# Sparse attention's threshold search: three best eights ahead of a flag's branch, and the largest scores moved from VectorE to GpSimd

## The chip, the core and the metric

One core of a Trainium2 chip runs the whole program. The metric is the device time of one execution in microseconds (us); less is better. Engines are named as in the profile: PE is TensorE, DVE is VectorE, ACT is ScalarE, POOL is GpSimd, SP issues DMAs.

## What is computed

Two transformer layers over 8 batches of 512 tokens, 128 channels. The change touches only the second layer's attention, which keeps for every query the 51 largest of 512 scores and sets the others to zero before the softmax:

```python
scores = jnp.einsum('bhqd,bhkd->bhqk', Q, K) / np.sqrt(d)      # 16 heads, d = 8
k_keep = int(s * (1.0 - SPARSITY))                             # 51 of 512
vals, idx = jax.lax.top_k(scores, k_keep)
sparse = jnp.zeros(...).at[rows, idx].set(vals)
attn = jax.nn.softmax(sparse, axis=-1)
out = jnp.einsum('bhqk,bhkd->bhqd', attn, V)
```

## The kernel before

`search_attention` handles the 8 x 16 batch-heads in 32 groups of four heads; a group has 16 tiles of 128 queries by 512 keys. For every query it looks for a threshold by counting: ScalarE counts in three rounds how many scores lie over a guess (L1333, and L1337 for the last round), GpSimd corrects the guess in between (`update`, L1090). The last few candidates are found as the eight largest below the guess: GpSimd multiplies scores and signs into `work` (a *product*, `under`, L1088, 128 x 512), VectorE takes its eight largest (an *eight*, L1397). With the count and the eight, VectorE picks the threshold of rank 51 (L1517 to L1524). Queries whose count is still too far off are collected in one extra row tile (`score_v`, L1183, L1458), counted once more and solved with an eight of its own (L1508). Queries that fail there too raise a flag; a tile with a flag is solved exactly in `take_out` (L1399).

The engines run as five programs of their own, in step by semaphores. Each goes through the groups with `emit(g, r, batch)`, where r = g mod 4; the loop body has four groups. Several groups are in flight: in step g, VectorE copies the scores of group g out of PSUM (*copy*, L1383), picks the thresholds of group g-2, and makes the *masks* (L1467) that drop keys below the threshold, for group g-3 or g-4 (16 slots each step). TensorE's order in a slot is: scores of a tile (L1253), the mask's matmul (L1272), then the exponent's two (L1281, L1282), and values (L1238, L1241) after every fourth; ScalarE takes the exponential of each (L1353) between its counts. Every slot's mask matmul waits for VectorE's mask before it (`s_mk`).

VectorE's step g, for a group with all stages: the mask of slot 0; the *head*: the flags from PSUM (L1494) and their maximum (L1495), `largest`, the largest score of each query plus its head's mean (L1501), the eight of the extra row (L1508), the load of the maximum into a register (L1509) and the branch (L1510). Behind it `middle` stands twice, with and without the flags' cases; each has eight, copy and mask in turn for slots 1 to 12:

```python
any_flag = dve.value_load(flags[0:1, 0:1], min_val=0, max_val=2 * P)
with dve.If(any_flag > 0):
    middle(g, r, batch, True)
with dve.Else():
    middle(g, r, batch, False)
```

Then comes the *tail*: `pick`, `thr`, the copy of the extra row's scores (L1458), `thr_plain` (L1527), `thr_all` (L1529), the two columns of `stat` (L1533, the threshold; L1535, the clipped and negated largest), and four short operations that split `stat` in three bf16 parts (L1542 to L1548). TensorE turns these, SP's DMAs place them as rows of the mask matmuls of a later step. ScalarE reads the second column of `stat` for `floor` (L1364) in slot 15.

GpSimd's step has, around the change: products 8 to 15 of the older group and 0 of the newer, `choose` (L1121, from the last counts to the selection of the extra row and its level), products 1 and 2, `join` (L1157, which waits for VectorE's `q_sel`, L1451), an `update`, products 3 to 5, an `update`, `close` (L1165, which waits for the extra row's count and ends with `fail`, from which TensorE makes the flags, L1259), the extra row's product (L1183), products 6 and 7. `wait_own` makes an engine wait for its own earlier results.

Of the kernel before, what the change touches and what calls it, by code (L numbers as in the profile page):

```python
# [7 lines left out]
ALU = mybir.AluOpType  # L8
# [265 lines left out]
def wait(eng, sem, value):  # L274


    if not (isinstance(value, int) and value <= 0):
        eng.wait_ge(sem, value)
# [565 lines left out]
def search_attention(nc, m, a):  # L844
# [13 lines left out]
    with ExitStack() as c:  # L858
# [53 lines left out]
        thr_all = sb("thr_all", [P, TILES])  # L912
# [28 lines left out]
        LAG = 1  # L941
        HALF = 64 + ROWS
        OLD, NEW = 42, 11
# [65 lines left out]
        with nc.Block() as blk:  # L1009
# [51 lines left out]
            def _(pool):  # L1061
# [4 lines left out]
                def emit(g, r, batch):  # L1066
# [4 lines left out]
                    def did(ins, s_=None):  # L1071
                        if s_ is None:
                            n[0] += 1
                            ins.then_inc(s_po, 1)
                        else:
                            ins.then_inc(s_, 1)
# [44 lines left out]
                    def choose():  # L1121

                        wait(pool, s_cnt, COUNTS * g)
                        wait(pool, s_sp, g - 2)
# [29 lines left out]
                        did(pool.tensor_scalar(low[:, par, :], nt[:, par, :], 0.0, None, ALU.is_ge))  # L1154
                        did(pool.tensor_scalar(ext[:, par, 0:TILES, 0], nt[:, par, :], -1.0, None, ALU.mult))
# [9 lines left out]
                    def close():  # L1165
# [11 lines left out]
                        did(pool.tensor_tensor(solved[:, par, :], sel[:, :], ok_v[:, 0:1].to_broadcast([P, TILES]), ALU.mult))  # L1177
                        wait_own()
                        did(pool.tensor_scalar(plain[:, par, :], solved[:, par, :], -1.0, 1.0, ALU.mult, ALU.add))
                        wait_own()  # L1180
                        did(pool.tensor_tensor(fail[:, par, :], wide[:, :], plain[:, par, :], ALU.mult), s_cfin)
# [187 lines left out]
            def _(dve):  # L1369
# [15 lines left out]

                def middle(g, r, batch, general):
# [5 lines left out]

                    def eight(j):

                        wait(dve, s_wk, TILES * (g - 2) + j + 1)
                        carry()
                        dve.max(ext[:, q, j, 1:9], work[:, j % 8, :]).then_inc(s_fin, 1)  # L1397
# [29 lines left out]
                    for s in range(1, 13):  # L1427
                        for _ in range(FINALS[s]):
                            eight(tile)
# [39 lines left out]
                def emit(g, r, batch):  # L1469
# [13 lines left out]
                    if finals(g):  # L1483
# [6 lines left out]
                        def wait_own():  # L1490
                            wait(dve, s_sel, 11 * (g - 2) + n[0])
# [5 lines left out]
                        wait_own()  # L1497
                        for k in range(2):
                            wait(dve, s_cf[k], TILES // 2 * (g - 1))
                        at = (r - 2) % QUADS * TILES  # L1500
                        did(dve.tensor_tensor(largest[:, :], rmax[:, q, :], m.mean[:, batch(2), at:at + TILES], ALU.add))  # L1501
                        wait_own()
# [5 lines left out]
                        dve.max(ext[:, q, TILES, 1:9], score_v[:, :]).then_inc(s_fin, 1)  # L1508
                        any_flag = dve.value_load(flags[0:1, 0:1], min_val=0, max_val=2 * P)  # L1509
                        with dve.If(any_flag > 0):  # L1510
                            middle(g, r, batch, True)
                        with dve.Else():
# [16 lines left out]
                        did(dve.scalar_tensor_tensor(thr_all[:, :], solved[:, q, :], thr[:, TILES:], thr_plain[:, :], ALU.mult, ALU.add))  # L1529
                        wait_own()  # L1530
                        st, sr = stat[:, q, :, :, :], stat_rest[:, :, :, :]
                        wait(dve, s_fl, g - 3)
                        dve.tensor_scalar(stat[:, q, :, :, 0].rearrange("p t i -> p i t"), thr_all[:, :].rearrange("p (i t) -> p i t", t=TB),  # L1533
                                          -0.5, None, ALU.mult).then_inc(s_sel, 1)
                        dve.tensor_scalar(stat[:, q, :, :, 1].rearrange("p t i -> p i t"), largest[:, :].rearrange("p (i t) -> p i t", t=TB),  # L1535
                                          0.0, -1.0, ALU.max, ALU.mult).then_inc(s_sel, 1)
                        n[0] += 2
# [760 lines left out]
```

## Time and profile before

| | us |
|---|---|
| median of 3 runs | 3785.1 |
| lowest, highest | 3782.34, 3807.63 |
| the profiled execution | 3788.73 |
| its span | 3786.9 |
| busy: PE, DVE, ACT, POOL | 2863.0, 2358.1, 2118.6, 1160.6 |

The span is the time from the first to the last instruction of one execution that the hardware profiler took; its own time is 1.8 us longer. The search is the stretch from about 1,100 to 2,920 us. Times in rows are counted from the start of the span. What stands in brackets behind a row is the idle time of the engine ahead of it and what ended it; "issue" means that no wait is seen. Instructions of the sequencer (loads of registers, semaphores, branches) are not counted as busy.

### The profile page before, as it was taken

What the parts mean: (1) busy time and instruction counts of PE and PEld (TensorE: products, weight loads), DVE (VectorE), ACT (ScalarE), POOL (GpSimd) and SP (SyncE); (2) the same over time, 40 slices, a digit from 0 to 9 for tenths busy, and PEclk for the clock granted to TensorE, in tenths of its full rate; (3) what the DMA queues carried; (4) which work ended last, traced back from release to release, by engine and by line L of the source; (5) the groups of instructions that cost most, each with busy time, mean ns of one, the idle gap of its engine ahead of it and who ended that gap; (6) DMA issues with size and microseconds to landing.
All of it is one profiled execution on the core that took longest, in us unless ns stands there. A gap on an engine that the chain in (4) does not pass through costs nothing. (4 is left out here: it accounts for less than half of the span.)

```text
span 3786.9 us, 66963 instructions
## 1 busy us (share of the span) xinstructions
PE 2863.0 (76%) x16367; PEld 1178.5 (31%) x16367; DVE 2358.1 (62%) x5178; ACT 2118.6 (56%) x4614; POOL 1160.6 (31%) x2620
## 2 busy tenths in 40 slices
PE   6888877997734775777777778777777747888878
PEld 4665655775510111111111111111111421222234
DVE  3454553334536777777787777778776425777745
ACT  2444432332358775778777787777773223666620
POOL 0000000001017664666656666665663010000000
PEclk8888888998655665655555655665566655999987
DMA  2000000000731100000100100100100062111100
GB/s 55 2 2 2 2 2 23 1 0 4 227 116 30 31 26 22 26 24 27 31 21 26 31 20 26 31 26 21 31 22 16 1 195 68 50 49 42 45 9 23
DMA packets 132826, 133.44 MB, mean 35 GB/s; under 512 B 16872, under 2 KB 115464, under 8 KB 132432
## 3 DMA queue, kind: packets, MB, share of 16 engines
q1 hardware_dynamic: 132432, 129.49, 11.9%
q14 instruction: 306, 2.51, 0.2%
q8 instruction: 88, 1.44, 0.2%
HBM read 73.73 MB, written 54.53 MB: 34 GB/s over the span
## 5 line engine op out<-in xcount | busy, mean ns | idle before, releaser
L1333 ACT ACTIVATE se_junk<-se_score,se_nt 128x512 bf16<-128x512 f32 x1024 | 725.9, 713 | 111.9 <-DVE se_score L1383 54.3
L1088 POOL TENSOR_TENSOR se_work<-se_side,se_score 128x512 f32<-128x512 bf16 x512 | 588.5, 1164 | 228.7 <-DVE se_ext L1397 189.6
L1353 ACT ACTIVATE se_w<-se_h_p 128x512 f32<-128x512 f32 x512 | 300.9, 588 | 396.0 <-PE se_h_p L1282 395.6
L1272 PE MATMUL se_g_p<-se_stack_q,se_stack_k 54*128 54x512 bf16 x512 | 289.0, 564 | 304.0 <-DVE se_drop L1467 299.3
L1467 DVE TENSOR_SCALAR se_drop<-se_g_p 128x512 bf16<-128x512 f32 x512 | 352.3, 688 | 162.3 <-PE se_g_p L1272 156.5
L1383 DVE TENSOR_SCALAR_CACHE_REDUCE se_score<-se_cb 128x512 f32<-128x512 f32 x512 | 346.9, 679 | 161.6 <-PE se_cb L1253 154.2
L1397 DVE MAX8 se_ext<-se_work 128x8 f32<-128x512 f32 x512 | 351.2, 687 | 96.7 <-issue 96.7
L1787 DVE TENSOR_REDUCE dn_stat<-dn_s_p 128x1 f32<-128x512 f32 x512 | 324.4, 684 | 132.9 <-PE dn_s_p L1729 129.6
L1337 ACT ACTIVATE se_side<-se_score,se_level 128x512 bf16<-128x512 f32 x512 | 362.4, 713 | 3.5 <-POOL se_level L1110 2.5
L1281 PE MATMUL se_h_p<-se_drop,se_neg_i 128*128 128x512 bf16 x512 | 291.3, 569 | 63.7 <-ACT se_w L1353 62.9
L1767 ACT ACTIVATE dn_e<-dn_h_p 128x1024 f32<-128x1024 f32 x256 | 252.5, 1023 | 149.8 <-PE dn_h_p L1720 146.4
L1253 PE MATMUL se_cb<-se_score_k,se_score_q 48*128 48x512 bf16 x512 | 275.6, 585 | 70.2 <-DVE se_score L1383 37.3
L1282 PE MATMUL se_h_p<-se_stack_q,se_stack_k 54*128 54x512 bf16 x512 | 288.7, 564 | 0.0
L1729 PE MATMUL dn_s_p<-dn_stack_k,dn_stack_q 48*128 48x512 bf16 x512 | 194.6, 417 | 94.0 <-DVE dn_stat L1787 57.3
L1238 PE MATMUL se_u_p<-se_w,se_vq 128*32 128x512 f32 x1024 | 246.5, 1056 | 0.7 <-ACT se_w L1353 0.7
L1272 PEld LDWEIGHTS se_g_p<-se_stack_q,se_stack_k 54*128 54x128 bf16 x512 | 53.0, 104 | 526.8 <-DVE se_drop L1467 445.1
L1955 POOL COPY li_hs<-h2T 128x512 f32<-128x512 f32 (+1 forms) x8 | 4.9, 622 | 643.4 <-POOLq L2207 544.8
L1333 ACT ACTIVATION_READ_ACCUMULATOR se_junk<-se_score,se_nt 128x1 f32 x1024 | 196.7, 192 | 0.0
L1708 PE MATMUL dn_u_p<-dn_e,dn_vq 128*32 128x512 f32 x1024 | 147.7, 651 | 6.7 <-ACT dn_e L1767 6.7
L1281 PEld LDWEIGHTS se_h_p<-se_drop,se_neg_i 128*128 128x128 bf16 x512 | 52.7, 103 | 317.3 <-ACT se_w L1353 175.5
L2049 ACT ACTIVATE ge_act<-ge_up_p 128x1024 f32<-128x1024 f32 x64 | 65.5, 1024 | 147.5 <-PE ge_up_p L2005 147.4
L2147 DVE SCALAR_TENSOR_TENSOR ge_acc<-ge_out_p,ge_share,ge_acc 128x128 f32<-128x128 f32 x224 | 64.7, 344 | 117.0 <-PE ge_out_p L2018 117.0
(346 smaller groups left out, 4949.3 us busy)
## 6 DMA issues: line engine op xcount, KB each, us to landing
parts<-ps_part SPq DMA_DIRECT2D x144, 128.0 KB, 2.3
se_stack_k<-parts SPq DMA_DIRECT2D x128, 96.0 KB, 2.6
parts<-pd_part SPq DMA_DIRECT2D x96, 128.0 KB, 2.4
v_store<-ps_v SPq DMA_DIRECT2D x8, 1024.0 KB, 4.5
se_vq<-v_store SPq DMA_DIRECT2D x32, 256.0 KB, 2.7
v_store<-pd_v SPq DMA_DIRECT2D x8, 1024.0 KB, 4.9
dn_vq<-v_store SPq DMA_DIRECT2D x32, 256.0 KB, 2.6
se_score_q<-parts SPq DMA_DIRECT2D x64, 96.0 KB, 2.3
```

The costliest lines, as they stand in the source:

```text
L1088: pool.tensor_tensor(work[:, j % 8, :], side[:, j, :], score[:, (r - back) % 2, j, :], ALU.mult).then_inc(s_wk, 1)
L1253: pe.matmul(cb[:, tile % 2, :], score_q[rows_of(i), r % 2, i // 2, t * P:(t + 1) * P], score_k[rows_of(i), r % 2, i // 2, :], start=True, ...
L1272: pe.matmul(g_p[:, :], stack_k[rows_of(i, STAT), q, SIDE_MASK, i // 2, at], stack_q[rows_of(i, STAT), q, i // 2, :], start=True, stop=True ...
L1281: pe.matmul(h_p[:, :], neg_i[:, :], drop[:, ch % 2, i, :], start=True, stop=False)
L1282: pe.matmul(h_p[:, :], stack_k[rows_of(i, STAT), q, SIDE_EXP, i // 2, at], stack_q[rows_of(i, STAT), q, i // 2, :], start=False, stop=True ...
L1333: act.activation(junk[:, n % 2, :], score[:, p, col, :], ACT.Sign, bias=nt[:, p, col:col + 1], accum_out=cs[:, p, rnd, col:col + 1]).then_ ...
L1337: act.activation(side[:, col, :], score[:, p, col, :], ACT.Sign, bias=level[:, p, col:col + 1], scale=-1.0, accum_out=cs[:, p, rnd, col:co ...
L1353: act.activation(w[:, ch % 2, i, :], h_p[:, :], ACT.Exp).then_inc(s_exp, 1)
L1383: dve.tensor_scalar(score[:, p, j, :], cb[:, j % 2, :], 1.0, LOW, ALU.mult, ALU.max, accum_out=rmax[:, p, j:j + 1]).then_inc(s_cf[j % 2], 1)
L1397: dve.max(ext[:, q, j, 1:9], work[:, j % 8, :]).then_inc(s_fin, 1)
L1467: dve.tensor_scalar(drop[:, ch % 2, i, :], g_p[:, :], 0.0, None, ALU.is_lt).then_inc(s_mk, 1)
L1787: dve.tensor_reduce(stat[:, r % 2, t, i:i + 1], s_p[:, n % 2, :], AX.X, ALU.max, negate=True).then_inc(s_max[n % 2], 1)
```

## The change

- VectorE takes the eights of tiles 0, 1 and 2 between the eight of the extra row and the flag's load, ahead of the branch; `middle` starts its own eights at tile 3.
- `largest` and the second column of `stat` are made by GpSimd at the end of `choose`, one step earlier. GpSimd waits there for the copies (`s_cf`) and for ScalarE's `floor` (`s_fl`).
- VectorE's `thr_all` and first column of `stat` become one operation; for it GpSimd's `close` stores `solved` and `plain` with the factor -0.5, and computes `fail` as a difference.

```diff
+        AHEAD = 3
...
 def choose():
     wait(pool, s_cnt, COUNTS * g)
+    for k in range(2):
+        wait(pool, s_cf[k], TILES // 2 * g)
...
     did(pool.tensor_scalar(low[:, par, :], nt[:, par, :], 0.0, None, ALU.is_ge))
+    at = (r - 1) % QUADS * TILES
+    did(pool.tensor_tensor(largest[:, :], rmax[:, par, :], m.mean[:, batch(1), at:at + TILES], ALU.add))
+    wait(pool, s_fl, g - 2)
+    wait_own()
+    did(pool.tensor_scalar(stat[:, par, :, :, 1].rearrange("p t i -> p i t"),
+                           largest[:, :].rearrange("p (i t) -> p i t", t=TB), 0.0, -1.0, ALU.max, ALU.mult))
     did(pool.tensor_scalar(ext[:, par, 0:TILES, 0], nt[:, par, :], -1.0, None, ALU.mult))
...
 def close():
...
-    did(pool.tensor_tensor(solved[:, par, :], sel[:, :], ok_v[:, 0:1].to_broadcast([P, TILES]), ALU.mult))
-    wait_own()
-    did(pool.tensor_scalar(plain[:, par, :], solved[:, par, :], -1.0, 1.0, ALU.mult, ALU.add))
-    wait_own()
-    did(pool.tensor_tensor(fail[:, par, :], wide[:, :], plain[:, par, :], ALU.mult), s_cfin)
+    did(pool.tensor_tensor(picked[:, :], sel[:, :], ok_v[:, 0:1].to_broadcast([P, TILES]), ALU.mult))
+    wait_own()
+    did(pool.tensor_scalar(solved[:, par, :], picked[:, :], -0.5, None, ALU.mult))
+    did(pool.tensor_scalar(plain[:, par, :], picked[:, :], 0.5, -0.5, ALU.mult, ALU.add))
+    wait_own()
+    did(pool.tensor_tensor(fail[:, par, :], wide[:, :], picked[:, :], ALU.subtract), s_cfin)
...
 middle(g, r, batch, general):
-    eight(tile)
+    if tile >= AHEAD:
+        eight(g, q, tile)
...
 emit(g, r, batch):
     released(dve, g, "flag")
-    wait_own()
     for k in range(2):
         wait(dve, s_cf[k], TILES // 2 * (g - 1))
-    at = (r - 2) % QUADS * TILES
-    did(dve.tensor_tensor(largest[:, :], rmax[:, q, :], m.mean[:, batch(2), at:at + TILES], ALU.add))
-    wait_own()
...
     dve.max(ext[:, q, TILES, 1:9], score_v[:, :]).then_inc(s_fin, 1)
+    for j in range(AHEAD):
+        eight(g, q, j)
     any_flag = dve.value_load(flags[0:1, 0:1], min_val=0, max_val=2 * P)
...
     did(dve.tensor_tensor(thr_plain[:, :], thr[:, 0:TILES], plain[:, q, :], ALU.mult))
     wait_own()
-    did(dve.scalar_tensor_tensor(thr_all[:, :], solved[:, q, :], thr[:, TILES:], thr_plain[:, :], ALU.mult, ALU.add))
-    wait_own()
...
-    dve.tensor_scalar(stat[...0], thr_all[...], -0.5, None, ALU.mult).then_inc(s_sel, 1)
-    dve.tensor_scalar(stat[...1], largest[...], 0.0, -1.0, ALU.max, ALU.mult).then_inc(s_sel, 1)
+    did(dve.scalar_tensor_tensor(stat[...0], by_head(solved[:, q, :]), thr[:, TILES:],
+                                 by_head(thr_plain[:, :]), ALU.mult, ALU.add))
```

## Rows read from the trace of the kernel before

**Rows 1.** Windows view: us, busy time of each engine, PEclk, DMA share, GB/s.
```profile
1599.90:1654.44 54.54, 41.20 (x139) 9.42 (x138) 41.91 (x93) 43.25 (x116) 34.79 (x81) 0.63 0.09 27
```

**Rows 2.** Timeline of VectorE: start us, us, engine line op, out<-in, [idle before <-releaser].
```profile
1599.98 0.15 DVE L1495 TENSOR_REDUCE se_flags<-se_db 1x1 int32<-1x16 f32 x1
1600.53 1.17 DVE L1501 TENSOR_TENSOR se_largest<-se_rmax,mean 128x16 f32<-128x16 f32 x1 [0.40 <-DVE se_flags L1495]
1601.99 0.69 DVE L1508 MAX8 se_ext<-se_score_v 128x8 f32<-128x512 f32 x1 [0.29 <-DVE se_largest L1501]
1605.59 0.69 DVE L1397 MAX8 se_ext<-se_work 128x8 f32<-128x512 f32 x1 [2.91 <-issue]
...
1606.80 0.69 DVE L1467 TENSOR_SCALAR se_drop<-se_g_p 128x512 bf16<-128x512 f32 x1
```

**Rows 3.** Timeline of TensorE and VectorE behind that mask.
```profile
1607.54 0.61 PE L1272 MATMUL se_g_p<-se_stack_q,se_stack_k 54*128 54x512 bf16 x1 [3.58 <-DVE se_drop L1467]
...
1612.30 0.60 PE L1272 MATMUL se_g_p<-se_stack_q,se_stack_k 54*128 54x512 bf16 x1
1612.94 0.69 DVE L1467 TENSOR_SCALAR se_drop<-se_g_p 128x512 bf16<-128x512 f32 x1 [1.22 <-PE se_g_p L1272]
```

**Rows 4.** Timeline of GpSimd beside the head.
```profile
1599.38 2.29 POOL L1088 TENSOR_TENSOR se_work<-se_side,se_score 128x512 f32<-128x512 bf16 x2
```

**Rows 5.** Source view of line 1501: xcount: duration ns min/median/max, first and last start us.
```profile
L1501 DVE TENSOR_TENSOR se_largest<-se_rmax,mean x32: 405/1166/1174, 1152.9 to 2881.8; 128x16 f32<-128x16 f32 x32
```

**Rows 6.** Timeline of VectorE in the last group.
```profile
2881.60 0.15 DVE L1495 TENSOR_REDUCE se_flags<-se_db 1x1 int32<-1x16 f32 x1
...
2882.47 0.69 DVE L1508 MAX8 se_ext<-se_score_v 128x8 f32<-128x512 f32 x1 [0.28 <-DVE se_largest L1501]
```

**Rows 7.** Source view of line 1377, 1605.3 to 1606.0 us.
```profile
L1377 DVEq EVENT_SEMAPHORE  x2: 21/21/21, 1605.5 to 1605.7; - x2
```

**Rows 8.** Source view of line 1431, 1443.4 to 1445 us.
```profile
L1431 DVEq TENSOR_LOAD <-se_flags x1: 300/300/300, 1443.8 to 1443.8; - x1
```

**Rows 9.** Timeline of VectorE around that load.
```profile
1444.57 0.69 DVE L1397 MAX8 se_ext<-se_work 128x8 f32<-128x512 f32 x1
```

**Rows 10.** Timeline of VectorE behind the branch, two other groups.
```profile
1934.27 0.69 DVE L1397 MAX8 se_ext<-se_work 128x8 f32<-128x512 f32 x1 [0.24 <-issue]
...
1661.36 0.70 DVE L1397 MAX8 se_ext<-se_work 128x8 f32<-128x512 f32 x1 [4.13 <-issue]
```

**Rows 11.** Timeline of the tail, VectorE and GpSimd.
```profile
1587.60 0.85 DVE L1527 TENSOR_TENSOR se_thr_plain<-se_thr,se_plain 128x16 f32<-128x16 f32 x1
1588.48 1.09 DVE L1529 SCALAR_TENSOR_TENSOR se_thr_all<-se_solved,se_thr,se_thr_plain 128x16 f32<-128x16 f32 x1
1589.61 1.09 DVE L1533 TENSOR_SCALAR se_stat<-se_thr_all 128x16 f32<-128x16 f32 x1
...
1590.81 0.20 DVE L1542 CAST se_stat_part<-se_stat 128x32 bf16<-128x32 f32 x1
...
1587.25 3.41 POOL L1088 TENSOR_TENSOR se_work<-se_side,se_score 128x512 f32<-128x512 bf16 x3
```

**Rows 12.** Timeline of the tail in the first group, VectorE and GpSimd.
```profile
1188.46 1.03 DVE L1542 CAST se_stat_part<-se_stat 128x32 bf16<-128x32 f32 x1
...
1187.15 3.41 POOL L1088 TENSOR_TENSOR se_work<-se_side,se_score 128x512 f32<-128x512 bf16 x3
```

**Rows 13.** Timeline of GpSimd at the end of `choose`.
```profile
1578.48 0.27 POOL L1154 TENSOR_SCALAR se_low<-se_nt 128x16 f32<-128x16 f32 x1
1578.71 0.28 POOL L1155 TENSOR_SCALAR se_ext<-se_nt 128x16 f32<-128x16 f32 x1
```

**Rows 14.** Timeline of GpSimd in `close`.
```profile
1597.69 0.21 POOL L1179 TENSOR_SCALAR se_plain<-se_solved 128x16 f32<-128x16 f32 x1 [0.20 <-POOL se_solved L1177]
1598.09 0.22 POOL L1181 TENSOR_TENSOR se_fail<-se_wide,se_plain 128x16 f32<-128x16 f32 x1 [0.18 <-POOL se_plain L1179]
```

**Rows 15.** Waits, 1430 to 2800 us: us in total, times, longest us.
```profile
POOL se_q_sel L1161 <- DVE se_q_sel L1451: 45.3, 24, 11.1
```

More of the change, by code:

```diff
@@ L911, in search_attention @@
         thr_plain = sb("thr_plain", [P, TILES])
-        thr_all = sb("thr_all", [P, TILES])
         largest = sb("largest", [P, TILES])
@@ L941, in search_attention @@
         LAG = 1
+        AHEAD = 3
         HALF = 64 + ROWS
-        OLD, NEW = 42, 11
+        OLD, NEW = 45, 11
         order = ["flag", "F0", "F1", "T"]
@@ L1384, in copy, with eight @@
                                       accum_out=rmax[:, p, j:j + 1]).then_inc(s_cf[j % 2], 1)
+                def eight(g, q, j):
+                    wait(dve, s_wk, TILES * (g - 2) + j + 1)
+                    carry()
+                    dve.max(ext[:, q, j, 1:9], work[:, j % 8, :]).then_inc(s_fin, 1)
                 def middle(g, r, batch, general):
@@ L1391, in middle @@
                     base = (TILES + 1) * (g - 2)
[L1393 to L1397, printed above, removed]
                     def take_out(j):
@@ L1490, in wait_own @@
                         def wait_own():
-                            wait(dve, s_sel, 11 * (g - 2) + n[0])
+                            wait(dve, s_sel, 8 * (g - 2) + n[0])
                         o = used(dve, g, "flag")
@@ L1528, in emit @@
                         wait_own()
-                        did(dve.scalar_tensor_tensor(thr_all[:, :], solved[:, q, :], thr[:, TILES:], thr_plain[:, :], ALU.mult, ALU.add))
-                        wait_own()
                         st, sr = stat[:, q, :, :, :], stat_rest[:, :, :, :]
+                        by_head = lambda x: x.rearrange("p (i t) -> p i t", t=TB)
                         wait(dve, s_fl, g - 3)
[L1533 to L1537, printed above, removed]
+                        did(dve.scalar_tensor_tensor(stat[:, q, :, :, 0].rearrange("p t i -> p i t"), by_head(solved[:, q, :]), thr[:, TILES:],
+                                                     by_head(thr_plain[:, :]), ALU.mult, ALU.add))
                         wait_own()
```

## The prediction

> **What bounds the kernel now.** I read the page's engine table first: no engine is near its limit. The slices put the search stage at about 1,100 to 2,920 us, and the page's chain of waits only follows the last stage, so it doesn't help here. Next came the windows view of one group of the search: of 54.54 us TensorE is busy 41.2, VectorE 41.9, ScalarE 43.3, GpSimd 34.8 [rows 1]. All idle for over 11 us, so the group is bound by a chain that passes from engine to engine. I followed that chain in the timelines, engine by engine.
>
> It begins with VectorE's head of a group. The flags' maximum is taken at 1599.98; `largest` then takes 1.17 us for 16 elements a partition; the best eight of the extra row begins at 1601.99; the register load of the flag and the branch follow, and the first best eight behind the branch begins only at 1605.59, with VectorE idle for 2.91 us. One copy and then the mask (L1467) follow at 1606.80 [rows 2]. TensorE has idled 3.58 us for that mask; its next column of work ends in the matmul at 1612.30, for which VectorE in turn waits 1.22 us [rows 3]. From there the chain goes through VectorE, ScalarE's exponentials, TensorE, the tail of thresholds on VectorE, and GpSimd's `close`, whose flags open the next head. So time taken out of head, tail or `close` should leave the group's period.
>
> **The change part by part.**
>
> *`largest` leaves the head.* It starts 0.55 us after the maximum and ends as GpSimd's products end: 1599.38 + 2.29 = 1601.67, against 1600.53 + 1.17 = 1601.70 [rows 2, 4]. Its 32 instances run from 405 to 1174 ns with the median at 1166 [rows 5], so in nearly all groups it is held by a product. Before the change the extra row's eight starts 2.01 us after the maximum [rows 2]; in the last group, where `largest` is not held, 0.87 us [rows 6]. Without it, it can't start later than 0.87, nor earlier than the 0.55 at which `largest` itself was issued. The same waits remain, so I take 0.81, close to the row of the last group: 1.20 us earlier, with 1.14 and 1.46 as bounds.
>
> *Three eights stand ahead of the load.* They cost no engine time more, but each must be issued first. The two counting events on both sides of one eight lie 0.2 us apart (1605.5 and 1605.7) [rows 7]; I take 0.22 for an eight, 0.66 for three, bounds 0.45 and 0.75. So the load comes 1.20 - 0.66 = 0.54 us earlier. It need not wait for the eights to run: in a group that takes the long branch, a load runs at 1443.8 while the eight issued before it only starts at 1444.57 [rows 8, 9]. Four eights of 0.6 us from start to start end some 2.4 us after the first, inside what load and branch take: VectorE idles 2.91 us there [rows 2], against 0.24 in a group that does not jump [rows 10].
> The gap itself stays, since the branch still jumps. The Trainium skill says the same of a taken branch that leaves the fetched window: the target's page must come by DMA first (Runtime: NRT & Kernel Launch, Instruction fetch mechanics). By that rule the gap depends on where code lies, so it can also grow (a rival below); the trace shows the gap, not the place.
>
> *Behind the branch.* Now the copy comes first instead of an eight: from the first instruction to the mask 0.6 us instead of 1.21 (1605.59 to 1606.80 [rows 2]). The mask thus comes 0.54 + 0.60 = 1.14 us earlier. The other two eights that left give nothing more: TensorE works without a pause from 1607.54 to 1612.90, and VectorE's next mask waits for that [rows 3]. Bounds for the head: 0 (the load waits after all until the third eight starts) and 1.46 - 0.45 + 0.60 = 1.61.
>
> *The tail.* Four operations of VectorE stand at 1587.60, 1588.48, 1589.61 and 1590.81; the first three take 0.85, 1.09 and 1.09 us, and three products of GpSimd run from 1587.25 to 1590.66 [rows 11]. Each ends as a product ends. The change makes two of three (`thr_all` goes into `stat`) and drops the short second `stat`. It looks like a gain of 1.1 to 1.4 us. But the cast that comes next would now begin inside the third product, and the one cast that did so took 1030 ns, while its products ran from 1187.15 to 1190.56 [rows 12]; free of one it takes 0.20 [rows 11]. So the cast ends with the third product, at about 1590.70 instead of 1591.01: 0.31 us. Bounds: 0.2 and 1.4 (a cast that slips through).
> The Trainium skill speaks against the larger gain too: a cast from SBUF to SBUF counts among the instructions that need the port pair which GpSimd holds for its whole instruction (SBUF — State Buffer, Practical consequences). By the rule the tail gives 0.31, without it 1.4; one instance of before agrees with it.
> The products keep their place relative to the tail, as both follow VectorE's `q_sel`.
>
> *GpSimd.* In `choose` two operations and a wait for the first are added. One of 16 elements takes 0.28 from one tensor [rows 13] and 0.22 from two, and a dependent one waits 0.18 [rows 14]: 0.22 + 0.18 + 0.28 = 0.68 us. Behind them stand two products and `join`, which waits for VectorE's `q_sel`: 45.3 us in 24 waits, one of them of 11.1, so 1.5 us each for the others [rows 15]. The 0.68 is hidden there; uncovered it would cost itself, as `join` opens the way to the tail. The added waits cost nothing: the copies ended before the counts that `choose` already waits for, and `floor` of two groups back precedes those counts in ScalarE's order. In `close` the middle step becomes two operations without a wait in between. Two such neighbours start 0.23 apart (1578.48, 1578.71) [rows 13], dependent ones 0.40 (1597.69, 1598.09) [rows 14]. The order before has two dependent steps behind the first operation, the new one the same two and one neighbour: some 0.20 us more, bounds 0.15 and 0.30. No DMA is moved, and SP's queue has nothing new in it.
>
> *Sum.* Per group 1.14 + 0.31 - 0.20 = 1.25 us. It counts for the 28 groups that run with all stages filled; three of them take the long branch, where the copy behind it comes earlier by about the same. 28 x 1.25 = 35.0, and some 1.4 us for two groups each at start and end, most of whose `largest` are not held: 36.4 us. The profiled execution took 3788.7 us (span 3786.9); 3788.7 - 36.4 = 3752.3. It lies 3.6 us above the median of the runs, 3785.1, from which the sum would give 3748.7. I forecast 3750. 1% of this kernel, about what a measurement can tell from no change, is 37.9 us, so the border is at 3747.2, in the middle of my own range, 3738 to 3762.
>
> **The rivals.**
> *More than the sum.* If the cast slips through, or the head gains its 1.61, or the shorter idle of TensorE speeds up its work, the group gains 1.1 us more or so: 28 x 1.1 = 31, 3720. For it speaks that no engine is full [rows 1]; against it the held cast and TensorE's own stretch of 5.4 us.
> *The branch takes the eights back.* If load or fetch waits for the queued eights, the head gives 0, and 28 x (0.31 - 0.20) = 3 us remain: 3786. Against it speaks the load that ran ahead [rows 8, 9].
> *A longer fetch.* In every fourth group VectorE idles 4.13 us behind the branch instead of 2.91 [rows 10, 2]. If the moved code puts the other three in that place, 21 groups lose up to 1.2, more likely half of it as some fall back: 15 to 25 us, 3770. Nothing in the trace says where the code will lie.
> *Slower: `join` comes late.* The two new operations on GpSimd write with a stride, and if they wait for VectorE or are slow, `join` passes `q_sel`, and products, tail and `close` move back by the excess. It costs from 1.5 us on, takes the whole gain from 1.5 + 1.25 = 2.75, and makes the kernel slower by over 1% from 2.75 + 1.35 = 4.1 us, 3788.7 + 28 x 1.35 = 3826 and above; at 3.2 us it would be 28 x 0.45 = 13 us slower, 3801. Against it: all 16-element operations there take 0.2 to 0.3 us, and two full products with the wait would be 2.5.
>
> **How the numbers follow.** Forecast 3750: 0.50, of which 0.22 below the border. More than the sum, 3720: 0.22. Eights taken back, 3786: 0.10. Longer fetch, 3770: 0.12. `join` late: 0.06, 0.04 of it over 1% slower. Faster 0.22 + 0.22 = 0.44, slower 0.04, within 1% 0.52. A range of 3720 to 3786 leaves out the late `join` and half of the higher gain, 0.17.
>
> **What would show it.** In the changed profile the extra row's eight should start 0.8 us after the maximum, three eights run while VectorE was idle, and the mask behind the branch come 5.7 us after the maximum, instead of 6.8 [rows 2]. In the tail the cast should take about 1 us. `join` should still wait for `q_sel`, by about 0.8 us. The group's period should be 53.3 us. The prediction is wrong if the load starts only as the third eight does, if the cast takes 0.2, if the gaps behind the branch differ, or if `join` starts at once.

## The result

The changed kernel takes 3731.1 us (median of 4 runs, 3730.37 to 3737.45) against 3784.7 for the kernel before on the same chip: 0.9849 times as long, with a 95% interval of 0.9816 to 0.9883. The forecast was 3750, from a sum of 36 us; the medians differ by 54. The profiled execution took 3730.4 us, with a span of 3728.5.

Where the time went is seen first from the flags' maximum, which each of the 32 groups of the search takes once. The source view of that line gives its count, its durations and the starts of the first and the last; the two rows are of the kernels before and after.

```profile
L1495 DVE TENSOR_REDUCE se_flags<-se_db x32: 150/152/153, 1152.7 to 2881.6; 1x1 int32<-1x16 f32 x32
```

```profile
L1505 DVE TENSOR_REDUCE se_flags<-se_db x32: 151/152/154, 1152.7 to 2831.1; 1x1 int32<-1x16 f32 x32
```

From first to last it is 1728.9 us before and 1678.4 after: 50.5 us less. The two profiled spans differ by 58.4 us; the other 7.9 lie behind the last maximum, and that stretch lasted 891 to 924 us in the profiles of all kernels below, so it tells nothing. I call the time from first to last maximum the *search* and compare by it as well. It is known from one profile of each kernel, and executions of one and the same kernel scatter: 23 of the kernel before, taken beside runs 1 to 4, took 3767 to 3814 us, and those with the lower mean clock granted to TensorE were mostly the longer (0.712 for the shortest, 0.695 for the longest). So a difference of some five us in the search says little by itself; what carries a reading then are the rows that repeat in every group.

The head of the group that answers to [rows 2], on VectorE:

```profile
1588.82 0.15 DVE L1505 TENSOR_REDUCE se_flags<-se_db 1x1 int32<-1x16 f32 x1
1589.46 0.70 DVE L1514 MAX8 se_ext<-se_score_v 128x8 f32<-128x512 f32 x1 [0.49 <-DVE se_flags L1505]
1590.08 1.86 DVE L1399 MAX8 se_ext<-se_work 128x8 f32<-128x512 f32 x3
1593.81 0.69 DVE L1392 TENSOR_SCALAR_CACHE_REDUCE se_score<-se_cb 128x512 f32<-128x512 f32 x1 [1.87 <-PE se_cb L1262]
...
1594.43 0.69 DVE L1477 TENSOR_SCALAR se_drop<-se_g_p 128x512 bf16<-128x512 f32 x1
```

The load of the flag and the branch, from the source views of their lines (duration in ns three times, then the start):

```profile
L1517 DVEq TENSOR_LOAD <-se_flags x1: 305/305/305, 1590.1 to 1590.1; - x1
...
L1518 DVEq COMPARE_BRANCH  x1: 63/63/63, 1590.8 to 1590.8; - x1
```

`largest` is gone, and the extra row's eight starts 0.64 us after the maximum instead of 2.01. The load runs at 1590.1, as the first of the three eights starts and long before the last ends. The mask stands 5.61 us behind the maximum; it was 6.82 [rows 2]. The wait in the copy's bracket must be read with care: it names the scores' matmul (L1262), but that one ended at 1592.00, as the row below shows. What held the copy until 1593.81 is the branch: behind it (1590.77) VectorE's sequencer does nothing until 1593.57.

```profile
1591.40 0.60 PE L1262 MATMUL se_cb<-se_score_k,se_score_q 48*128 48x512 bf16 x1
```

The page's DMA view of that gap, 1590.8 to 1593.6, shows a transfer of the instruction queue (packets, MB, share) and nothing else:

```profile
DMA packets 1, 0.01 MB, mean 3 GB/s; under 512 B 0, under 2 KB 0, under 8 KB 0
...
q14 instruction: 1, 0.01, 0.9%
```

Of the 28 groups for which all stages are filled, 25 jump in the kernel before, and in each of their gaps an instruction packet of 8 KB starts 0.96 to 1.29 us behind the branch; in the three that don't jump none falls between the branch and the next instruction. The trace doesn't tell for which engine a packet comes. The six long gaps have two each; but so have most of the shorter ones with r = 0, so their number alone doesn't set the length.

The tail answers to [rows 11]: VectorE first, then GpSimd.

```profile
1576.88 0.84 DVE L1535 TENSOR_TENSOR se_thr_plain<-se_thr,se_plain 128x16 f32<-128x16 f32 x1
1577.76 1.10 DVE L1540 SCALAR_TENSOR_TENSOR se_stat<-se_solved,se_thr,se_thr_plain 128x16 f32<-128x16 f32 x1
1578.89 1.09 DVE L1546 CAST se_stat_part<-se_stat 128x32 bf16<-128x32 f32 x1
1580.02 0.19 DVE L1548 TENSOR_TENSOR se_stat_rest<-se_stat,se_stat_part 128x32 f32<-128x32 f32 x1
...
1576.53 3.40 POOL L1088 TENSOR_TENSOR se_work<-se_side,se_score 128x512 f32<-128x512 bf16 x3
```

One held operation fewer, and the cast has taken its place: it ends at 1579.98, with the third product at 1579.93. Its mean over all 32 is 1010 ns.

GpSimd's `close` [rows 14] and the wait of `join` [rows 15], the latter from 1430 to 2760 us:

```profile
1585.88 0.21 POOL L1185 TENSOR_TENSOR se_picked<-se_sel,se_ok_v 128x16 f32<-128x16 f32 x1 [0.18 <-POOL se_ok_v L1183]
1586.29 0.28 POOL L1187 TENSOR_SCALAR se_solved<-se_picked 128x16 f32<-128x16 f32 x1 [0.20 <-POOL se_picked L1185]
1586.54 0.21 POOL L1188 TENSOR_SCALAR se_plain<-se_picked 128x16 f32<-128x16 f32 x1
1586.93 0.22 POOL L1190 TENSOR_TENSOR se_fail<-se_wide,se_picked 128x16 f32<-128x16 f32 x1 [0.18 <-POOL se_plain L1188]
```

```profile
POOL se_q_sel L1169 <- DVE se_q_sel L1461: 26.3, 21, 10.5
```

`solved` and `plain` start 0.25 apart without a wait between them. `join` still waits, by (26.3 - 10.5) / 20 = 0.79 us a time where it was 1.5.

The 28 filled groups fall in three kinds, with means worked out from the starts in the timelines: 19 plain groups with r of 0 to 2, six with r = 3, and three that take the long branch for flags.

| mean us, before / after | 19 plain | six, r = 3 | three with flags |
|---|---|---|---|
| period | 54.77 / 53.16 | 56.21 / 53.93 | 68.58 / 65.80 |
| maximum to the extra row's eight | 2.00 / 0.64 | 2.01 / 0.63 | 1.98 / 0.63 |
| from there to the next mask | 4.93 / 5.03 | 6.06 / 5.04 | 7.07 / 7.43 |
| end of `middle`, last mask to `pick` | 0.60 / 0.60 | 0.60 / 0.60 | 1.74 / 0.60 |
| tail, `pick` to the end of the cast | 5.37 / 5.05 | 5.34 / 5.34 | 4.77 / 5.15 |
| extra row's count to `fail` | 3.54 / 3.78 | 3.83 / 3.78 | 3.63 / 3.78 |

The plain groups follow the forecast's terms: 1.36 - 0.10 + 0.32 - 0.24 = 1.34 us. Their period fell by 1.61; the other 0.27 lies in stretches that the table leaves out and that the forecast took as fixed (0.11 between the first mask and `pick`, the rest between the cast and the extra row's count). The six with r = 3 gain another 1.02 us behind the branch: their long gap has become like the others.

### The profile page after: what moved, and what is told of

Read it like the earlier page. It is cut to its first block and busy times, and to the rows that moved or that the text cites. A ratio compares the mean times of both kernels' runs of the same rounds, so it can differ in the third digit from the quotient of the medians.

```text
span 3728.5 us, 66798 instructions
## 1 busy us (share of the span) xinstructions
PE 2818.1 (76%) x16288; PEld 1174.1 (31%) x16367; DVE 2321.7 (62%) x5082; ACT 2119.6 (57%) x4614; POOL 1183.2 (32%) x2716
## 3 DMA queue, kind: packets, MB, share of 16 engines
q1 hardware_dynamic: 132432, 129.49, 12.1%
## 5 line engine op out<-in xcount | busy, mean ns | idle before, releaser
L1262 PE MATMUL se_cb<-se_score_k,se_score_q 48*128 48x512 bf16 x512 | 278.3, 590 | 66.9 <-DVE se_score L1392 34.1
L1290 PE MATMUL se_h_p<-se_drop,se_neg_i 128*128 128x512 bf16 x433 | 247.3, 571 | 44.6 <-ACT se_w L1362 44.1
```

Of the source, the lines that this page charges most:

```text
L1262: pe.matmul(cb[:, tile % 2, :], score_q[rows_of(i), r % 2, i // 2, t * P:(t + 1) * P], score_k[rows_of(i), r % 2, i // 2, :], start=True, ...
L1290: pe.matmul(h_p[:, :], neg_i[:, :], drop[:, ch % 2, i, :], start=True, stop=False)
```

## The experiments

Twelve kernels. Ratios are to the kernel before on the same chip; the search is from one profile of each.

| run | median us | ratio, 95% interval | first and last maximum | search |
|---|---|---|---|---|
| changed kernel | 3731.1 | 0.9849 (0.9816 to 0.9883) | 1152.7, 2831.1 | 1678.4 |
| 1: one eight ahead | 3713.9 | 0.9798 (0.9767 to 0.9829) | 1154.8, 2821.8 | 1667.0 |
| 2: none ahead | 3738.3 | 0.9871 (0.9835 to 0.9907) | 1148.9, 2839.4 | 1690.5 |
| 3: before, eights alone | 3783.6 | 0.9993 (0.9963 to 1.0023) | 1151.6, 2875.7 | 1724.1 |
| 4: before, code shifted | 3781.8 | 0.998 (0.9958 to 1.0002) | 1159.0, 2883.1 | 1724.1 |
| 5: products later | 3667.1 | 0.9689 (0.9661 to 0.9717) | 1146.1, 2762.8 | 1616.7 |
| 6: `fail` first | 3720.7 | 0.981 (0.978 to 0.984) | 1150.4, 2813.6 | 1663.2 |
| 7: common path first | 3678.4 | 0.9716 (0.9685 to 0.9747) | 1148.1, 2769.3 | 1621.2 |
| 8: the same, one eight ahead | 3675.6 | 0.9701 (0.9677 to 0.9725) | 1151.8, 2772.7 | 1620.9 |
| 9: tail of two operations | 3751.0 | 0.9911 (0.9876 to 0.9947) | 1147.0, 2834.9 | 1687.9 |
| 10: `choose` longer | 3747.7 | 0.9919 (0.9888 to 0.995) | 1152.6, 2842.2 | 1689.6 |
| 11: before, common path first | 3697.2 | 0.9768 (0.9733 to 0.9802) | 1151.2, 2788.4 | 1637.2 |
| 12: runs 5, 6 and 7 together | 3619.3 | 0.957 (0.9538 to 0.9601) | 1150.8, 2716.2 | 1565.4 |

### What are the eights ahead worth? (runs 1 to 3)

```diff
-        AHEAD = 3
+        AHEAD = 1
```

> The changed kernel with one best eight ahead of the load in place of three. Theory (each eight ahead costs the load its issue, 0.22 us, and together they save only the one eight of 0.60 us that would stand first behind the branch): the load comes 0.44 us earlier, the first mask behind the branch too, so 28 x 0.44 = 12 us less than the changed kernel, about 3719. Rival (eights ahead fill the idle time behind the branch, each worth its 0.60): two eights more behind the branch, 28 x 1.2 = 34 us more, about 3765.

The search is 11.4 us shorter than with three, where 12 were expected; the intervals of the two ratios still touch. VectorE's head in run 1:

```profile
1591.15 0.70 DVE L1514 MAX8 se_ext<-se_score_v 128x8 f32<-128x512 f32 x1 [0.49 <-DVE se_flags L1505]
1591.76 0.67 DVE L1399 MAX8 se_ext<-se_work 128x8 f32<-128x512 f32 x1
1595.19 0.69 DVE L1392 TENSOR_SCALAR_CACHE_REDUCE se_score<-se_cb 128x512 f32<-128x512 f32 x1 [2.75 <-PE se_cb L1262]
```

VectorE idles 0.9 us longer in the gap than with three eights, and yet the copy starts 4.04 us after the extra row's eight instead of 4.35. Filling the gap with work is worth nothing here; what each eight costs is its issue ahead of the load. The mean from the extra row's eight to the mask is 4.60 us, 0.43 less than with three.

```diff
-        AHEAD = 3
+        AHEAD = 0
```

> The changed kernel with no eight ahead of the load: only the move of the largest scores to GpSimd and the merged threshold are left. Theory: the load comes 0.66 us earlier, one eight of 0.60 stands again first behind the branch, so 28 x -0.06 = -2 us: about 3729, within 10 us of the changed kernel. If the long gap behind the branch in every fourth group comes back, 7 us more, about 3736. Rival (eights ahead fill idle time): 28 x 1.8 = 50 us more, about 3781.

The search is 12.1 us longer than the changed kernel's, not 2 shorter: a miss, but far from the rival's 50. Most of it is a pause that is new. VectorE behind the branch in a group with r = 1:

```profile
1539.65 0.70 DVE L1399 MAX8 se_ext<-se_work 128x8 f32<-128x512 f32 x1 [3.13 <-issue]
1540.26 0.67 DVE L1392 TENSOR_SCALAR_CACHE_REDUCE se_score<-se_cb 128x512 f32<-128x512 f32 x1
1541.93 0.08 DVE L1392 DVE_READ_ACCUMULATOR se_score<-se_cb 128x1 f32 x1 [1.00 <-issue]
```

Between a copy and the read of its own accumulator 1.00 us passes with no wait; it is there in all seven groups with r = 1, 0.93 to 1.29 us each, 7.4 together, and in no group of the changed kernel. The read is the third instruction of VectorE behind the branch. As to the other 4.7 us, the three groups with flags are 1.54 us longer each, 4.6 together, as a pause at the end of their long branch is 1.91 us instead of 0.60; what the rest of the groups gain and lose about cancels.

```diff
 kernel before:
+        for j in range(AHEAD):
+            eight(g, q, j)
         any_flag = dve.value_load(flags[0:1, 0:1], min_val=0, max_val=2 * P)
```

> The kernel before with only the three eights put ahead of the load; the largest scores stay in VectorE's head. Theory: +0.66 for their issue, -0.60 for the eight that leaves, 28 x 0.06 = 2 us more than before, 3786; if moving the code by itself removes the long gap behind the branch in six groups, 7 us less, about 3779. Rival (the eights are the gain): 28 x -0.6 to -1.8, 3768 to 3734.

The search is 4.8 us shorter than before. In the 19 plain groups the way from the extra row's eight to the mask is 5.05 us instead of 4.93, where 0.06 more was forecast; in the six with r = 3 it fell from 6.06 to 5.01. So the eights alone gain nothing, and what little the run gains is the long gap (6 x 1.05 = 6.3 us).

### Does the long gap hang on where the code lies? (run 4)

```diff
 kernel before, VectorE's program:
+                for _ in range(64):
+                    dve.sem_inc(s_pass2, 1)
```

> The kernel before with 64 extra semaphore increments at VectorE's program start, so all its later code lies 64 instructions further on and nothing else differs. Theory (the gap behind the branch depends on where the code lies): the long gap of 3.4 to 4.1 us, now in every fourth group, moves to another of the four or vanishes; the total changes by at most 8 us either way. Rival (it hangs on what that group does, not on the place): the long gap stays in the same group, the time stays 3785 within 3 us.

The group with r = 3 that idled 4.13 us before [rows 10] now shows 2.98:

```profile
1670.08 0.69 DVE L1400 MAX8 se_ext<-se_work 128x8 f32<-128x512 f32 x1 [2.98 <-issue]
```

All six long gaps are gone, none has appeared elsewhere, and the search is 4.8 us shorter. (A seventh, 3.89 us from the branch to the first eight, in a group ahead of the 28, is the same in both kernels.) Behind the 64 increments at the program's start nothing but the place of the code differs. Not all of a long gap lies behind the branch: of the 1.13 us by which these groups exceed the plain ones in the kernel before, 0.37 lies ahead of it, as their branch comes 1.02 us after the extra row's eight instead of 0.65. The ratio alone, 0.998, could not have told this.

### Who holds the tail? (runs 5 and 9)

```diff
-                    unders((3, 4, 5), 1)
                     if scores(g):
                         update(g, new, 0, 1)
+                    unders((3, 4, 5), 1)
```

> The changed kernel with GpSimd's products 3 to 5 moved behind the update that follows them, away from VectorE's tail. Theory (three products hold thr_plain, stat and the cast for 0.84, 1.10 and 1.09 us where free ones take some 0.2): the tail ends up to 2.3 us earlier per group, 28 x 2.3 = 64 us less than the changed kernel, about 3667, less what the products, now beside the normalization of attn, hold there (one or two operations by up to 0.9 each: 3690 to 3715). Rival (the three operations are slow by themselves, or time in the tail is not on the chain): 3731 within 5 us, and the operations keep their 0.84 to 1.10 in the profile.

The search is 61.7 us shorter than the changed kernel's, and the whole 64 us less: 3667. VectorE's tail, then GpSimd:

```profile
1556.95 0.17 DVE L1535 TENSOR_TENSOR se_thr_plain<-se_thr,se_plain 128x16 f32<-128x16 f32 x1
1557.15 0.25 DVE L1540 SCALAR_TENSOR_TENSOR se_stat<-se_solved,se_thr,se_thr_plain 128x16 f32<-128x16 f32 x1
1557.43 0.20 DVE L1546 CAST se_stat_part<-se_stat 128x32 bf16<-128x32 f32 x1
...
1559.60 0.31 DVE L1591 TENSOR_TENSOR se_tot<-se_db,se_tot 128x144 f32<-128x144 f32 x1
1559.94 1.15 DVE L1595 TENSOR_TENSOR se_tot<-se_tot,se_floor 128x144 f32<-128x144 f32 x1
...
1558.64 3.47 POOL L1088 TENSOR_TENSOR se_work<-se_side,se_score 128x512 f32<-128x512 bf16 x3
```

The same three operations take 0.17, 0.25 and 0.20 us; in the changed kernel 0.84, 1.10 and 1.09. The products now stand beside the normalization, where they hold one operation, L1595, whose two inputs both lie in SBUF: 1.15 us. Its neighbour, with one input from PSUM, takes 0.31 under the same product. The Trainium skill has it so: a VectorE instruction with two SBUF inputs contends with a GpSimd instruction that reads SBUF (SBUF — State Buffer, Practical consequences); both rows agree.

```diff
-        did(scalar_tensor_tensor(stat[...0], solved, thr[:, TILES:], thr_plain, mult, add))
+        did(scalar_tensor_tensor(thr_all, solved, thr[:, TILES:], thr_plain, mult, add))
+        wait_own()
+        did(tensor_scalar(stat[...0], thr_all, 1.0, None, mult))
```

> The changed kernel with its one operation for the threshold column split again in two, thr_all and then stat (the second column stays with GpSimd, and close keeps its factors). Theory (the products hold whatever stands in the tail until the third ends): the cast is then free again and the tail is 0.31 us longer, as before the change: 28 x 0.31 = 9 us more than the changed kernel, about 3740. Rival (an operation fewer is worth its full 1.1 us): 28 x 1.1 = 31 us more, about 3762.

The search is 9.5 us longer, where 9 were expected and the rival had 31; the cast takes 0.20 again. The agreement with 9 is in part luck: the tail itself is only 0.21 to 0.27 us longer, as the short second `stat` that the tail before also had is not back. The total is 20 us longer, but the stretch behind the search alone took 923.9 us in this profile, against 897.4 for the changed kernel, so the search is the better witness.

### Is `close` on the chain, and is `choose` covered? (runs 6 and 10)

```diff
     did(picked = sel * ok_v)
     wait_own()
+    did(fail = wide - picked, s_cfin)
     did(solved = -0.5 * picked)
     did(plain = 0.5 * picked - 0.5)
     wait_own()
-    did(fail = wide - picked, s_cfin)
-    pool.sem_inc(s_pass, 1)
```

> The changed kernel with fail right behind picked in GpSimd's close; solved and plain follow it, with a wait for them ahead of the extra row's product. Theory (close is on the chain that opens the head): fail comes 0.65 us earlier, 28 x 0.65 = 18 us less than the changed kernel, about 3713; the product comes some 0.2 us later, covered by the 1.2 us that the extra row's eight comes after it. Rival (the head waits for something else, the product or TensorE): 3731 within 5 us.

`fail` comes 0.66 us earlier behind the extra row's count (3.12 instead of 3.78), and the search is 15.2 us shorter, where 18 were expected; the period of the plain groups fell by 0.62 us. So `close` is on the chain. Some 1.8 us of the 15.2 are not its merit: a pause of GpSimd ahead of its products, which the six groups with r = 3 have in the changed kernel (shown below, where the forecast is judged), is absent here, and their tail takes 5.04 us instead of 5.34. The intervals of the two ratios overlap. GpSimd's `fail` in run 6, 0.39 us behind `picked` where it was 1.05:

```profile
1579.68 0.21 POOL L1185 TENSOR_TENSOR se_picked<-se_sel,se_ok_v 128x16 f32<-128x16 f32 x1 [0.18 <-POOL se_ok_v L1183]
1580.07 0.22 POOL L1187 TENSOR_TENSOR se_fail<-se_wide,se_picked 128x16 f32<-128x16 f32 x1 [0.18 <-POOL se_picked L1185]
```

```diff
+    for _ in range(3):
+        wait_own()
+        did(pool.tensor_scalar(low[:, par, :], nt[:, par, :], 0.0, None, ALU.is_ge))
     did(pool.tensor_tensor(largest[:, :], rmax[...], m.mean[...], ALU.add))
```

> The changed kernel with three more dependent operations of 0.27 us, each with its wait of 0.18, at the end of GpSimd's choose (the row low is written again with the same values): 1.35 us more before join. Theory (join now waits 0.7 us for q_sel, so that much is covered and the rest moves products, tail and close): 28 x 0.65 = 18 us more than the changed kernel, about 3749. Rivals: nothing is covered, 28 x 1.35 = 38 us more, 3769; or join is not on the way to the tail, 3731 within 5 us.

The search is 11.2 us longer: less than the 18 of the theory, far less than 38, and not nothing. GpSimd at `join` and at products 3 to 5:

```profile
1574.34 1.16 POOL L1172 TENSOR_TENSOR se_q_sel<-se_q_sel 112x512 bf16<-112x512 bf16 x1
...
1578.54 3.41 POOL L1088 TENSOR_TENSOR se_work<-se_side,se_score 128x512 f32<-128x512 bf16 x3
```

`join` starts with no idle time ahead of it, as in 27 of the 28 groups. The period of the 19 plain groups grew by 0.43 us, less than the 0.65 forecast, that of the three with flags by 0.63, and that of the six with r = 3 fell by 0.37; the rest of the 11.2 lies in the periods at the ends. So there was cover, as the forecast had it: the change used 0.68 us of it, some 0.8 were left, and what goes beyond that costs. How much a step beyond it costs, this run doesn't settle: the products now start later beside the tail, which is 0.85 us shorter in the plain groups.

### What does the jump itself cost? (runs 7, 8 and 11)

```diff
-        with dve.If(any_flag > 0):
-            middle(g, r, batch, True)
-        with dve.Else():
-            middle(g, r, batch, False)
+        with dve.If(any_flag < 1):
+            middle(g, r, batch, False)
+        with dve.Else():
+            middle(g, r, batch, True)
```

> The changed kernel with the two bodies of the branch exchanged: the body without flags comes first and is reached without a jump, the other behind it; three eights stay ahead. Theory (the idle 2.7 us behind the branch is the price of the taken jump): the gap of 2.7 falls to 0.1 in 25 groups; the first copy then waits for the three eights, which end 2.4 us after the extra row's start, instead of 4.4, so 2.0 earlier; the jump over the other body at the end of the middle now costs 1.1 there (as in the groups with flags) but the tail, whose end hangs on the products, loses only some 0.5 of it: 25 x -1.5 = -37, the three groups with flags +5: about 3699. Rival (the jump costs as much at the end of the middle as it did at its start): 3731 within 10 us, with 2.0 less in the head and 2.0 more ahead of the tail.

3678.4 us: more than expected, the search being 57.2 us shorter. VectorE's head, and around the jump over the other body at the end of `middle`:

```profile
1571.04 1.86 DVE L1399 MAX8 se_ext<-se_work 128x8 f32<-128x512 f32 x3
1573.14 0.69 DVE L1392 TENSOR_SCALAR_CACHE_REDUCE se_score<-se_cb 128x512 f32<-128x512 f32 x1 [0.23 <-PE se_cb L1262]
...
1551.22 1.21 DVE L1461 TENSOR_TENSOR se_q_sel<-se_db,se_score_q 112x1024 bf16<-112x1024 f32 x1
1552.35 0.68 DVE L1399 MAX8 se_ext<-se_work 128x8 f32<-128x512 f32 x1
...
1554.75 0.68 DVE L1477 TENSOR_SCALAR se_drop<-se_g_p 128x512 bf16<-128x512 f32 x1
1555.36 0.34 DVE L1525 TENSOR_TENSOR se_pick<-se_ranks,se_count 128x153 f32<-128x153 f32 x1
```

```profile
L1518 DVEq COMPARE_BRANCH  x1: 51/51/51, 1552.3 to 1552.3; - x1
```

The gap behind the load is gone: the mask comes 3.23 us after the extra row's eight instead of 5.03, 1.8 earlier of the 2.0 expected. The jump has moved to the end of `middle`, and there I had priced it at 0.5 us; it costs 0.04 (last mask to `pick`, 0.64 instead of 0.60). The rows show why: the sequencer jumps at 1552.3, while VectorE still has the end of `q_sel`, two eights, two copies and a mask in its queue, 3.0 us of work, until `pick` at 1555.36. In each of the 25 plain and r = 3 groups an instruction packet starts 0.98 to 1.27 us behind this jump, beside that work. The cover is only just enough: in the four of them whose packet starts 1.26 or 1.27 us behind it, `pick` comes some 0.2 us late.

Of the plain groups' 2.30 us a group only 1.80 is the head. Another 0.59 lies between the first mask and `pick`, where nothing was edited. The clock granted to TensorE over the search was 0.60 here, and 0.61 in runs 5 and 12, against 0.58 in the changed kernel; what part of these three gains is the clock's, no run separates.

A jump isn't dear by itself. In the three groups with flags of the kernel before, 44 of 48 tiles skip `take_out`, a short way on within `middle`; L1435 stands behind what is skipped:

```profile
L1432 DVEq COMPARE_BRANCH  x1: 56/56/56, 1940.5 to 1940.5; - x1
...
L1435 DVEq EVENT_SEMAPHORE  x1: 21/21/21, 1940.7 to 1940.7; - x1
```

From this branch to L1435 it is 0.19 to 0.54 us in all 44; from the branch over a whole `middle` to the sequencer's next instruction, 2.75 us and more.

```diff
 run 7:
-        AHEAD = 3
+        AHEAD = 1
```

> As the run with the common path first, but with one eight ahead of the load in place of three. Theory: without a gap the three eights are what the first copy waits for, so two of them fewer let it start 1.2 us earlier, 25 x 1.2 = 30 us less than that run, about 3669. Rival (eights ahead are free time won, two more behind the branch cost 0.6 each later): 0 to 30 us more than that run.

The search is the same, 1620.9 against 1621.2: my theory fell. VectorE's copy, and TensorE ahead of it:

```profile
1576.74 0.69 DVE L1392 TENSOR_SCALAR_CACHE_REDUCE se_score<-se_cb 128x512 f32<-128x512 f32 x1 [1.42 <-PE se_cb L1262]
...
1573.68 1.93 PE L1247 MATMUL se_u_p<-se_w,se_vq 128*32 128x512 f32 x8
1575.38 0.65 PE L1250 MATMUL se_u_p<-se_drop,se_vpq 128*32 128x512 bf16 x4
1575.97 0.60 PE L1262 MATMUL se_cb<-se_score_k,se_score_q 48*128 48x512 bf16 x1
```

Here the bracket tells the truth: the matmul ends at 1576.57 and the copy starts at 1576.74. Without the gap the copy waits for TensorE's scores, which stand behind twelve matmuls of values, so the eights ahead cost nothing and gain nothing.

Run 11 makes the exchange of run 7 in the kernel before, with nothing of the change.

> The kernel before, with nothing of the change, but the two bodies of its branch exchanged so that the common one is reached without a jump. Theory (the gap of the jump is larger than all that the change takes out of the head): the first mask comes 2.8 us earlier in 19 groups and 3.9 in the six with the long gap, the three groups with flags lose 1.7: 19 x 2.8 + 6 x 3.9 - 5 = 72 us less than before, about 3713. Rival (TensorE's values set the first mask, as in the changed kernel with exchanged bodies, and the move of the largest scores is worth nothing there): 95 us less, about 3690.

The search is 91.7 us shorter than before, near the rival's 95, and the mask comes 2.8 us earlier in the plain groups, as the theory had it. The total is 78.7 us less than that of the kernel before on the same chip (3775.9), between the two. The first eight behind the branch in run 11:

```profile
1583.68 0.69 DVE L1397 MAX8 se_ext<-se_work 128x8 f32<-128x512 f32 x1 [0.25 <-issue]
```

This one edit of two exchanged bodies gains more than the whole change. And with it in place the change adds only 1637.2 - 1621.2 = 16 us to the search, not 50: TensorE's values take over as what the first copy waits for.

### Together (run 12)

The diffs of runs 5, 6 and 7, all three in the changed kernel.

> The changed kernel with products 3 to 5 behind the update, fail right behind picked, and the common body first. Theory (the three lie one after the other on the same chain: tail 2.3, close 0.65, head 2.0): the gains add, 62 + 15 + 55 = 132 us less than the changed kernel, about 3599. Rival (with the head shorter, TensorE's own stretch takes over the end of the others): half of the two smaller gains is lost, 3630 to 3660.

3619.3 us, 0.957 times the kernel before: the fastest of all. The search is 113.0 us shorter than the changed kernel's; the three gains were 61.7 + 15.2 + 57.2 = 134.1. So 21 us are lost; the total lies between the theory's 3599 and the rival's 3630 to 3660. The flags' matmul on TensorE in run 12, and the one of the changed kernel, tell of a part of them:

```profile
1564.69 0.21 PE L1267 MATMUL se_db<-se_fail,se_one 128*1 128x16 f32 x2
```

```profile
1587.30 0.21 PE L1268 MATMUL se_db<-se_fail,se_one 128*1 128x16 f32 x2 [0.99 <-POOL se_fail L1190]
```

In the changed kernel it waits 0.99 us for `fail` here, some 1.3 in the mean of the 28 groups; in run 12 it doesn't wait in 19 of the 28, as TensorE is busy with its own column until then. In run 5, with the tail alone shortened, it waits 0.43 us in 19 of the 28 groups, less than the 0.66 by which run 6 brings `fail` forward. That `fail` first is worth less once the tail is short is read from these waits; no run has only the two edits together.

## Why the prediction came out as it did

The sign was right and most of the mechanism, and the size was 14 us too small in the search (36.4 forecast, 50.5 measured). The 3731 lies within 3720 to 3786 but outside my own narrower range, 3738 to 3762, and beyond the border of 1%, for which I had given 0.44. By its steps:

- *`largest` leaves the head.* Right, with a term too small: "I take 0.81" from the maximum to the extra row's eight, measured 0.64, so 1.36 us gained instead of 1.20. That is 28 x 0.16 = 4.5 us.
- *Three eights ahead.* Right: 0.66 for their issue against 0.60 for the eight that leaves, 0.06 more in all; measured 0.10 more in the plain groups, and 0.12 in run 3, where they stand alone. Run 1 shows the issue cost directly: two eights fewer, 0.43 us earlier.
- *"The gap itself stays."* Right for the plain groups and wrong for the six with r = 3, and a differing gap was one of my own signs of being wrong. I had seen that the gap depends on where code lies, and counted it only as a loss. Moving the code removed the long gap, 6 x 1.02 = 6 us. Run 4 gets the same by a shift alone, so this part of the gain is no merit of the change.
- *The three groups with flags* were to gain "about the same", 1.25 us; they gained 2.78, another 4.6 us. Most of it is the pause at the end of the long branch, 1.74 to 0.60 us. Runs 1 and 2 have that pause again (1.99 and 1.91), though nothing differs there but the number of eights, so it goes with the place of the code too, as far as the traces tell.
- *The tail.* Right for the plain groups: 0.32 us for the 0.31 forecast, by the cast held in the third product. In the six with r = 3 it gained nothing: GpSimd itself pauses there, 0.35 us or so ahead of its products, which start later: 6 x 0.31 = 1.9 us less. Runs 5 and 9 show the mechanism from both sides. GpSimd in one of the six:

```profile
1683.49 3.40 POOL L1088 TENSOR_TENSOR se_work<-se_side,se_score 128x512 f32<-128x512 bf16 x3 [0.36 <-issue]
```

- *`close`* costs 0.24 instead of 0.20 in the plain groups, and nothing in the six. *`choose`* is covered, as run 10 shows from its edge.
- *28 groups at 1.25 us, and 1.4 us at the ends.* By the periods, against 1.25 us each, the plain groups gained 19 x 0.36 = 6.8 us more, the six 6 x 1.03 = 6.2 and the three 4.6; the three periods at the ends, forecast to gain 1.4, became 2.0 longer, 3.4 less. That is the 14 us. Of the 6.8 the terms above give 1.7; the other 5.1 (0.27 a group) has no term in the forecast, and its cause is open, as is that of the loss at the ends. So the forecast is as near as it is partly because a loss stands against gains that it did not foresee.

The rival of eights taken back by the branch falls with run 3, and that of a late `join` with the 0.79 us that `join` still waits (in 25 of the 28 groups; in three it starts almost at once). The 3720 of "more than the sum" lies closer than my own number in the total, but not for the reasons I gave: the casts are held, and the clock granted to TensorE over the search is the same, as the windows of before and after show (0.58 of full speed, a mean over its levels of 1.2 and 2.4 GHz; third column from the end).

```profile
1152.70:2881.60 1728.90, 1263.35 (x4124) 287.38 (x4122) 1313.80 (x2871) 1315.38 (x3494) 1076.57 (x2468) 0.58 0.09 25
```

```profile
1152.70:2831.10 1678.40, 1237.64 (x4049) 288.38 (x4122) 1277.67 (x2779) 1316.57 (x3494) 1099.28 (x2561) 0.58 0.09 26
```

What stays open: the plain groups' 0.27 us, the loss at the ends, the part of the clock in runs 5, 7 and 12, the rest of the 21 us lost in run 12, and which property of the code's place makes a gap long. The runs show only that it is the place. That the gap is a fetch of code is read from three things together, the packet in each gap, the cheap short jump and run 4; no run measures the fetch itself.

## What to carry to other kernels

When an engine idles behind a branch, look at which body stands first: reaching the common one without a jump gained 92 us of the search and 79 of the total here (run 11), and in run 7 the jump at its end was almost free because the engine still had 3 us of work queued. Work placed in such a gap gained nothing, as the gap's length is not set by the engine; its issue even delayed the load. And before cutting operations that another engine holds, move what holds them: one operation fewer in the tail gave 0.3 us a group, three products moved gave 2.3.

## What was unexpected of the hardware

- From the branch to the sequencer's next instruction it took 2.75 to 3.09 us over a whole `middle` in the kernel before, 3.46 to 3.80 at one place of the code, 0.19 to 0.54 for a short jump, and 0.08 or 0.09 where it was not taken. With 3 us of queued work beside it the long jump cost 0.04 (run 7). Over the search of the changed kernel the queue q14 brought 282 packets, 2.31 MB in all, some 8 KB each. The Trainium skill says that a taken branch out of the fetched window waits for its target's page (Runtime: NRT & Kernel Launch, Instruction fetch mechanics); the packets in the gaps, and their absence where nothing jumps, agree.
- A pause without a wait can also fall a little behind a jump's target: between a copy and the read of its accumulator, the second and third instruction there (1.00 us in run 2).
- A releaser in the timeline can be long done: the copy at 1593.81 names a matmul that ended at 1592.00.
